# Three stack buffers in place of two for the 8-wide-head attentions, each loaded from DRAM two steps ahead

## The chip, the cores and the metric

One core of a Trainium2 chip runs the whole program. The metric is the device time of one execution in microseconds (us); a profile of one execution gives the trace that is read here.

## What is computed

The program is a stack of twelve sublayers over x, 2 sequences of 1024 tokens, 128 wide. Two of them are the attentions that the change touches; the rest (experts, product keys, a delta rule, quantized feed-forward, a 64-wide-head attention) is left as it is. Cut to what matters:

```python
# L1_attn: 16 heads of 8, causal
q, k = _rope(_rms_norm(q, q_norm_w), _rms_norm(k, k_norm_w), cos, sin)
attn = softmax(where(causal, einsum('bhqd,bhkd->bhqk', q, k) * HEAD_DIM ** -0.5, -inf))
out = einsum('bhqk,bhkd->bhqd', attn, v);  return out @ w_proj.T
# L3_attn: 16 heads of 8, causal, another softmax
a = clip(where(causal, scores, -inf), -100, 100);  e = exp(a - max(a))
p = e / (sum(e) + 1e-6) + 1e-8;  p = p / sum(p)
```

## The kernel before

`attn_small` computes both attentions, with `rope` true for the first (called attention 1 below) and false for the second (attention 3). Each engine runs its own instruction list in order, and semaphores join them.

**Prologue.** q and k are projected in eight units of 512 tokens (four per sequence) and each is split into three bf16 pieces, so that sums of nine products of pieces keep float32 accuracy. The pieces go to DRAM (`store_pieces`, SyncE, L788) through two on-chip buffers: unit n may be split by ScalarE (L1024) only when the store of unit n-2 has landed. GpSimd meanwhile fills the constant rows of the tile `stack` (L1089 to L1092) and signals `stack_ready`; SyncE waits for that between the first half of the stores and the first load.

**Steps.** There are eight steps: two sequences by four groups of four heads. A step needs its group's pieces in `stack`, 72 rows of 9 terms by 8 dimensions, for q and for k. `load_stack` (L798) brings them with 18 DMAs, each of 8 rows. `stack` has two buffers, and step li uses buffer li % 2.

In step li, TensorE forms the scores of step li in 32 slots m (`scores`, L912, slot m = key block j, head g), ScalarE exponentiates them (L1078; in attention 3 VectorE clips them first, L1248), and TensorE mixes them with v (`mix`, L927, after every fourth slot). Between these slots TensorE forms the *next* step's scores in row form (`row_scores`, L877) and VectorE takes their maxima (L1183). Row scores start at slot 0 in attention 1 and at slot 4 in attention 3, and end at slot 23. The maxima of the next step then travel to DRAM and back into row 96 of the stack (`move_max`, L804 and L806), and the next step's first score waits for them (`max_loaded`).

So step li reads two buffers: its own, and that of step li + 1 for the row scores. SyncE's part of a step is

```python
sp.wait_ge(s("mixed"), (li + i0) * JT)
load_stack(li + 1, 1 - u)
...
move_max(li + 1, 1 - u)
```

where the wait is for the last mix of step li - 1, the last reader of buffer 1 - u. The load of step li + 1 thus starts when step li starts.

Of the kernel before, what the change touches and what calls it, by code (L numbers as in the profile page):

```python
# [17 lines left out]
BF16 = mybir.dt.bfloat16  # L18
# [3 lines left out]
P = 128  # L22
B, T, D = 2, 1024, 128
N = B * T
CH = 512
# [18 lines left out]
DH, GROUPS = 8, 4  # L44
JT = T // P
# [645 lines left out]
PIECES = 3  # L691
TERMS = PIECES * PIECES
MAXROW = 96
HG = 4
# [4 lines left out]
def attn_small(k, L, rep):  # L699
# [12 lines left out]
    TC = CH // P  # L712
    FIRST, LAST = 0 if rope else HG, (JT - 2) * HG
    KL = 16 * 2 * TERMS
    with ExitStack() as ctx:
        w_in = k.sb(ctx, "as_win", [P, 3, P])
        w_out = k.sb(ctx, "as_wout", [P, P])
        pick = k.sb(ctx, "as_pick", [P, HG * (DH + 1)])
        o_tok = k.sb(ctx, "as_otok", [P, JT, P])
        rden = k.sb(ctx, "as_rden", [P, JT, HG, 1])  # L720
        stack = k.sb(ctx, "as_stack", [P, 2, 2, HG, T], BF16)
        v_all = k.sb(ctx, "as_vall", [P, STEPS8, JT, HG, 32])
        v = k.sb(ctx, "as_v", [P, 2, JT, P])
        mx = k.sb(ctx, "as_mx", [P, 2, HG, JT])
# [6 lines left out]
        if rope:  # L731
            full = k.sb(ctx, "as_full", [P, 2, CH])
            rest = k.sb(ctx, "as_rest", [P, 2, CH])
            piece = k.sb(ctx, "as_piece", [P, 2, PIECES, CH], BF16)
            table = k.sb(ctx, "as_table", [P, 2, T])
            nw = k.sb(ctx, "as_nw", [P, 2])
            nws = k.sb(ctx, "as_nws", [P, 2])
            turn = k.sb(ctx, "as_turn", [P, 2, CH])
            qkn = k.sb(ctx, "as_qkn", [P, 2, CH])
        else:  # L740
            maxsel = k.sb(ctx, "as_maxsel", [P, P], BF16)
            floor = k.sb(ctx, "as_floor", [P, HG, T])
            efloor = k.sb(ctx, "as_efloor", [P, HG, T])
            later = k.sb(ctx, "as_later", [P, JT, P])
            clipped = k.sb(ctx, "as_clipped", [P, 2, T])
            vsum = k.sb(ctx, "as_vsum", [P, STEPS8, HG, DH])
            weight = k.sb(ctx, "as_weight", [P, JT, HG, 1])
            smooth = k.sb(ctx, "as_smooth", [P, JT, HG, DH])

            full = floor[:, 0, :].rearrange("p (a n) -> p a n", a=2)  # L750
            rest = floor[:, 1, :].rearrange("p (a n) -> p a n", a=2)
            piece = floor[:, 2:4, :].rearrange("p a n -> p (a n)")[:, 0:PIECES * CH].bitcast(BF16)\
                .rearrange("p (a z n) -> p a z n", a=2, z=PIECES)
# [21 lines left out]
        with nc.Block() as block:  # L775
            @block.sync
            def _(sp):
                sp.dma_start(w_in[:].rearrange("p z m -> p (z m)"), d[src + "_win"]).then_inc(s("win_loaded"), 16)
                sp.dma_start(w_out[:], d[src + "_wout"]).then_inc(s("wout_loaded"), 16)
                sp.dma_start(pick[:], d["pick"]).then_inc(s("wout_loaded"), 16)  # L780
                if rope:
                    sp.dma_start(table[:].rearrange("p z t -> p (z t)"), d["rope"]).then_inc(s("table_loaded"), 16)
                    sp.dma_start(nw[:], d["a1_nw"]).then_inc(s("table_loaded"), 16)
                def store_pieces(lo, hi):
                    for n in range(lo, hi):
                        z, c = UNIT[n]
                        sp.wait_ge(s("pieces"), u0 + n + 1)
                        sp.dma_start(k.pieces[z][:, :, c * CH:(c + 1) * CH].rearrange("a p t -> p a t"), piece[:, n % 2])\  # L788
                            .then_inc(s(f"pieces_stored_{n % 2}"), 16)
                    for par in range(2):  # L790
                        sp.wait_ge(s(f"pieces_stored_{par}"), 8 * (u0 + hi))

                def load_stack(li, u):
                    grp, b = li % GROUPS, li // GROUPS
                    for term in range(TERMS):
                        for z, p in ((q_of, term // PIECES), (k_of, term % PIECES)):
                            view = k.pieces[z][p].rearrange("(q g r) t -> q r g t", q=GROUPS, g=HG)
                            sp.dma_start(stack[term * DH:(term + 1) * DH, u, z],  # L798
                                         view[ds(grp, 1), :, :, ds(b * T, T)].rearrange("a r g t -> (a r) g t"))\
                                .then_inc(s("stack_loaded"), 16)  # L800

                def move_max(li, u):
                    sp.wait_ge(s("mpieces"), li + i0 + 1)
                    sp.dma_start(k.maxima.rearrange("a (n i) -> n a i", i=P), mpiece[:]).then_inc(s("max_stored"), 16)  # L804
                    sp.wait_ge(s("max_stored"), 16 * (li + i0) + 16)
                    sp.dma_start(stack[MAXROW:MAXROW + PIECES, u, q_of].rearrange("p g t -> p (g t)"), k.maxima)\  # L806
                        .then_inc(s("max_loaded"), 16)

                def step(li, u, first=False, last=False):
                    if not last:  # L810
                        sp.wait_ge(s("mixed"), (li + i0) * JT)
                        load_stack(li + 1, 1 - u)
                    if not last:
                        move_max(li + 1, 1 - u)

                store_pieces(0, HALF)
                sp.wait_ge(s("stack_ready"), rep + 1)
                load_stack(0, 0)
                store_pieces(HALF, UNITS)
                move_max(0, 0)  # L820
                drive(step)

            @block.tensor
            def _(pe):
# [44 lines left out]
                def row_scores(li, u, n):  # L869

                    t, g, lo, hi = STRETCHES[n]
                    end = (t + 1) * P
                    if n == 0:
                        pe.wait_ge(s("stack_loaded"), KL * (li + i0) + KL)
                    if n >= 2:
                        pe.wait_ge(s("max"), (li + i0) * NS + n - 1)
                    mm = nc.tensor.matmul(k.bank[:, 4 + n % 2, 0:hi - lo], stack[0:TERMS * DH, u, q_of, g, t * P:end],  # L877
                                          stack[0:TERMS * DH, u, k_of, g, lo:hi], start=True, stop=True)
                    if hi == end:
                        mm = nc.tensor.matmul(k.bank[:, 4 + n % 2, t * P - lo:end - lo], k.ident16[:], k.maskn16[:],  # L880
                                              start=False, stop=True, skip_group_check=True)
                    mm.then_inc(s("rowscores"), 1)
# [9 lines left out]
                def floors(li, u, g):  # L892

                    if g >= 1:
                        pe.wait_ge(s("floor"), li * HG + g)
                    for c in range(2):
                        mm = nc.tensor.matmul(SIDE[:, c * CH:(c + 1) * CH], maxsel[0:MAXROW + PIECES, :],
                                              stack[0:MAXROW + PIECES, u, q_of, g, c * CH:(c + 1) * CH], start=True, stop=True)
                    mm.then_inc(s("minus_max"), 1)

                def scores(li, u, m):

                    j, g = divmod(m, HG)
                    if m >= 2:
                        if rope:
                            pe.wait_ge(s("exp"), (li + i0) * SLOTS + m - 1)
                        else:
                            pe.wait_ge(s("scores_read"), li * SLOTS + m - 1)
                    out = pairs[m % 2]
                    for c in range(j // 4, 2):  # L910
                        lo = max(c * CH, j * P)
                        nc.tensor.matmul(out[:, lo:(c + 1) * CH], stack[0:MAXROW + PIECES, u, k_of, g, j * P:(j + 1) * P],  # L912
                                         stack[0:MAXROW + PIECES, u, q_of, g, lo:(c + 1) * CH], start=True, stop=True)
                    nc.tensor.matmul(out[:, j * P:(j + 1) * P], k.ident16[:], k.maskt16[:],  # L914
                                     start=False, stop=True, skip_group_check=True).then_inc(s("scores"), 1)

# [169 lines left out]
            def _(pool):  # L1086
                g_ = nc.gpsimd

                g_.memset(stack[64:96], 0.0)  # L1089
                for u in range(2):  # L1090
                    g_.memset(stack[96:128, u, q_of], 0.0)
                    r = g_.memset(stack[96:128, u, k_of], 1.0)  # L1092
                r.then_inc(s("stack_ready"), 1)
# [38 lines left out]
            def _(dve):  # L1132
                vec = nc.vector
                if not rope:
                    vec.memset(maxsel[0:96], 0.0)
                    vec.memset(maxsel[96:128], 1.0)
                    vec.memset(later[:, JT - 1, :], 0.0).then_inc(s("floor_ready"), 1)
                norm_dve(k, dve, L)
                if rope:
                    dve.wait_ge(s("table_loaded"), 32)  # L1140
                    vec.tensor_scalar(nws[:, 0:1], nw[:, 0:1], SCALE, None, ALU.mult)
# [1226 lines left out]
```

## Time and profile before

| | before |
|---|---|
| median of 3 runs | 4230.3 us (4224.77 to 4232.13) |
| the profiled execution | 4233.0 us |
| its span, first to last instruction | 4230.9 us |
| TensorE busy / VectorE busy / ScalarE busy | 3329.7 / 2327.4 / 1597.4 us |
| mean granted share of the TensorE clock | 0.849 |
| steps of attention 1 in the trace | from about 1940 to 2434 us |
| steps of attention 3 in the trace | from about 3560 to 4160 us |

Busy shares are means over twelve unlike sublayers; the two attentions have to be read in their own stretches. A granted clock of 1.00 is 2.4 GHz and of 0.50 is 1.2 GHz. What stands in brackets behind an instruction of a timeline is how long its engine sat idle before it and which event ended that.

### The profile page before, as it was taken

To read this page: it belongs to the slowest core of one execution; us is meant where nothing else is said; L and a number is where in the kernel's file an instruction comes from. 1 tells how busy PE (TensorE), PEld (TensorE's weight loads), DVE (VectorE), ACT (ScalarE), POOL (GpSimd) and SP (SyncE) were. 2 spreads that over 40 slices of the span, in tenths; PEclk is the share of its full clock that TensorE was granted. 3 is DMA by queue.
4 is the path that set the end of the run, shared out by engine and by line. 5 is a ranking of instruction groups with operands and counts; after the bars stand their busy time and mean duration, and the time that the engine had idled before them with its cause. 6 is when DMAs were issued, how large, how long until landed. Compare 5 with 4: busy or idle time off the path is not lost. (4 is left out here: it accounts for less than half of the span.)

```text
span 4230.9 us, 44462 instructions
## 1 busy us (share of the span) xinstructions
PE 3329.7 (79%) x15826; PEld 1753.7 (41%) x15826; DVE 2327.4 (55%) x5795; ACT 1597.4 (38%) x2280; POOL 795.6 (19%) x602
## 2 busy tenths in 40 slices
PE   6777889999987777655657768997599985776777
PEld 4777633333336777422323344443244432222223
DVE  6888656667668887164434313334533334665664
ACT  4544445555546444222323322222122232333334
POOL 2566200000005654430000031110011133000000
PEclk8899999999998899776777878998799985666768
DMA  2000000000000000211110021000000002011000
GB/s 86 1 1 1 20 0 1 0 1 1 1 10 1 1 1 21 70 49 20 16 24 12 13 72 58 0 0 4 25 21 0 0 21 40 12 19 17 12 13 15
DMA packets 44537, 72.16 MB, mean 17 GB/s; under 512 B 13253, under 2 KB 30571, under 8 KB 42404
## 3 DMA queue, kind: packets, MB, share of 16 engines
q1 hardware_dynamic: 41780, 66.04, 6.6%
q0 software_dynamic: 2560, 3.58, 0.3%
q8 instruction: 114, 1.87, 0.2%
q14 instruction: 83, 0.68, 0.1%
HBM read 58.29 MB, written 17.78 MB: 18 GB/s over the span
## 5 line engine op out<-in xcount | busy, mean ns | idle before, releaser
L1993 PE MATMUL banks<-sq,pr_e 128*128 128x128 f32 x4096 | 523.7, 296 | 170.6 <-DVE pr_e L2195 170.6
L1993 PEld LDWEIGHTS banks<-sq,pr_e 128*128 128x128 f32 x4096 | 518.7, 212 | 176.7 <-issue 176.7
L2121 POOL TENSOR_TENSOR pr_pair<-pr_sims 128x1024 f32<-128x1024 f32 x256 | 481.1, 1912 | 350.7 <-DVE pr_e L2195 350.0
L877 PE MATMUL banks<-as_stack 72*128 72x512 bf16 (+3 forms) x768 | 293.3, 423 | 300.8 <-DMA as_stack<-pieces_k 198.7
L1183 DVE TENSOR_REDUCE as_mx<-banks 128x1 f32<-128x512 f32 (+3 forms) x512 | 290.3, 586 | 325.3 <-PE banks L880 251.0
L2087 ACT ACTIVATE banks<-pr_pair,pr_shift 128x1024 f32<-128x1024 f32 x256 | 283.3, 1114 | 329.6 <-DVE pr_e L2195 274.8
L564 ACT ACTIVATE a_e<-banks,a_shift,a_length 128x1024 f32<-128x1024 f32 x256 | 294.3, 1200 | 253.1 <-PE banks L436 253.1
L2195 DVE SCALAR_TENSOR_TENSOR pr_e<-pr_pair,pr_best,banks 128x1024 f32<-128x1024 f32 x256 | 317.8, 1272 | 46.6 <-ACT banks L2087 44.6
L1078 ACT ACTIVATE as_e<-as_clipped 128x1024 f32<-128x1024 f32 (+7 forms) x256 | 171.4, 680 | 323.9 <-DVE as_clipped L1248 323.9
L877 PEld LDWEIGHTS banks<-as_stack 72*128 72x128 bf16 x768 | 83.9, 112 | 495.6 <-DVE as_mx L1183 192.9
L912 PE MATMUL banks<-as_stack 99*128 99x512 bf16 (+3 forms) x768 | 256.1, 399 | 39.4 <-DMA as_stack<-maxima 16.2
L1078 ACT ACTIVATE as_e<-banks 128x1024 f32<-128x1024 f32 (+7 forms) x256 | 160.5, 649 | 325.7 <-PE banks L914 324.8
L1747 DVE TENSOR_TENSOR m_h<-m_g,banks 128x512 f32<-128x512 f32 (+1 forms) x208 | 142.5, 686 | 239.8 <-ACT m_g L1660 239.8
L436 PE MATMUL banks<-a_unit,a_keys 64*128 64x512 f32 x1024 | 257.1, 621 | 15.1 <-ACT a_e L564 13.9
L1248 DVE SCALAR_TENSOR_TENSOR as_clipped<-banks,as_floor 128x1024 f32<-128x1024 f32 (+7 forms) x256 | 189.5, 753 | 132.2 <-PE banks L914 111.1
L449 PE MATMUL banks<-a_e,a_v 128*64 128x512 f32 x1024 | 248.3, 605 | 0.0
L1681 POOL TENSOR_TENSOR xT<-xT,m_wy 128x512 f32<-128x512 f32 x72 | 91.2, 1266 | 769.4 <-DVE m_wy L1756 768.3
L647 DVE TENSOR_TENSOR a_esum<-a_esum,a_e 128x1024 f32<-128x1024 f32 x192 | 222.5, 1215 | 11.7 <-ACT a_e L564 11.7
L1621 PE MATMUL banks<-xn,m_w 128*128 (+1 forms) x416 | 222.2, 616 | 6.1 <-DVE m_h L1747 3.9
L1660 ACT ACTIVATE m_g<-banks 128x512 f32<-128x512 f32 (+1 forms) x208 | 123.5, 595 | 247.5 <-PE banks L1622 247.5
L1622 PE MATMUL banks<-xn,m_w 128*128 (+1 forms) x416 | 214.5, 597 | 0.0
L927 PE MATMUL banks<-as_e,as_v 128*32 128x512 f32 (+3 forms) x1536 | 208.6, 666 | 0.3 <-ACT as_e L1078 0.3
(325 smaller groups left out, 4887.5 us busy)
## 6 DMA issues: line engine op xcount, KB each, us to landing
as_stack<-pieces_q SPq DMA_DIRECT2D x144, 64.0 KB
as_stack<-pieces_k SPq DMA_DIRECT2D x144, 64.0 KB
m_w<-m_w SPq DMA_DIRECT2D x4, 2048.0 KB
m_w<-m_w SPq DMA_DIRECT2D x4, 1504.0 KB, 7.8
m_w<-m_w SPq DMA_DIRECT2D x2, 1664.0 KB, 13.7
m_sent<-m_empty SPq DMA_DIRECT2D x2, 1560.0 KB, 12.6
m_taken<-m_sent SPq DMA_DIRECT2D x16, 195.0 KB, 4.3
m_back<-m_got SPq DMA_DIRECT2D x8, 256.0 KB, 3.8
```

What stands on the lines that cost most here:

```text
L436: mm = nc.tensor.matmul(k.bank[:, 2 * h + c, :], keys[rows, it % 2, j * P:(j + 1) * P], unit[rows, it % 2, c * CH:(c + 1) * CH], start=Tru ...
L449: mm = nc.tensor.matmul(k.bank[cols, 4 + c, :], v[:, b * JT + j, p * P + 64 * h:p * P + 64 * h + 64], e[:, n % RING, h, c * CH:(c + 1) * C ...
L564: nc.scalar.activation(e[:, n % RING, h, :], SCORE[h], ACT.Exp, bias=shift[:, head + h:head + h + 1], scale=length[:, it // PAIRS * JT + j ...
L647: vec.tensor_tensor(esum[:, it % 2, h, :], before, e[:, n % RING, h, :], ALU.add).then_inc(s("esum"), 1)
L877: mm = nc.tensor.matmul(k.bank[:, 4 + n % 2, 0:hi - lo], stack[0:TERMS * DH, u, q_of, g, t * P:end], stack[0:TERMS * DH, u, k_of, g, lo:hi ...
L912: nc.tensor.matmul(out[:, lo:(c + 1) * CH], stack[0:MAXROW + PIECES, u, k_of, g, j * P:(j + 1) * P], stack[0:MAXROW + PIECES, u, q_of, g, ...
L1078: nc.scalar.activation(e[:, j % 2 * HG + g, j * P:], x[:, j * P:], ACT.Exp).then_inc(s("exp"), 1)
L1183: vec.tensor_reduce(to, k.bank[:, 4 + n % 2, 0:hi - lo], AX.X, ALU.max).then_inc(s("max"), 1)
L1993: mm = nc.tensor.matmul(k.bank[:, 4 + ec // 4, (ec % 4) * P:(ec % 4 + 1) * P], e[:, u, h, ec * P:(ec + 1) * P], diag[:, u, h, :], start=h ...
L2087: nc.scalar.activation(k.two_banks(2 * (h % 2)), pair[:, h % RING].rearrange("p a b -> p (a b)"), ACT.Exp, bias=shift[:, u, h:h + 1]).then ...
L2121: g.tensor_tensor(pair[:, h % RING], a, b, ALU.add).then_inc(s("pairs"), 1)
L2195: v.scalar_tensor_tensor(out=e[:, u, h, :], in0=pair[:, h % RING].rearrange("p a b -> p (a b)"), scalar=best[:, u, h, TOPK - 1:TOPK], in1= ...
```

## The change

`stack` gets three buffers (step li uses buffer li % 3). Step li now loads the pieces of step li + 2, after the same wait, and steps 0 and 1 are both loaded in the prologue, ahead of the second half of the stores. The completion counts go to two semaphores, one for even and one for odd steps. The third buffer's room comes from attention 3, where `later` and `clipped` now lie in `k.sq` and `k.std`; so the memset of `later` moves behind the normalization. GpSimd has a third buffer to fill.

```diff
+    STACKS = 3
-        stack = k.sb(ctx, "as_stack", [P, 2, 2, HG, T], BF16)
+        stack = k.sb(ctx, "as_stack", [P, STACKS, 2, HG, T], BF16)
...
-            later = k.sb(ctx, "as_later", [P, JT, P])
-            clipped = k.sb(ctx, "as_clipped", [P, 2, T])
+            later = k.sq[:].rearrange("p c n -> p (c n)")[:, 0:JT * P].rearrange("p (j m) -> p j m", j=JT)
+            clipped = k.std[:].rearrange("p c n -> p (c n)").rearrange("p (a t) -> p a t", a=2)
...
-                def load_stack(li, u):
+                def load_stack(li):
+                    u = li % STACKS
...
-                                .then_inc(s("stack_loaded"), 16)
+                                .then_inc(s(f"stack_loaded_{li % 2}"), 16)
...
                 def step(li, u, first=False, last=False):
+                    if li + 2 < STEPS8:
+                        sp.wait_ge(s("mixed"), (li + i0) * JT)
+                        load_stack(li + 2)
                     if not last:
-                        sp.wait_ge(s("mixed"), (li + i0) * JT)
-                        load_stack(li + 1, 1 - u)
-                    if not last:
-                        move_max(li + 1, 1 - u)
+                        move_max(li + 1)
 
                 store_pieces(0, HALF)
                 sp.wait_ge(s("stack_ready"), rep + 1)
-                load_stack(0, 0)
+                load_stack(0)
+                load_stack(1)
                 store_pieces(HALF, UNITS)
-                move_max(0, 0)
+                move_max(0)
                 drive(step)
...
                     if n == 0:
-                        pe.wait_ge(s("stack_loaded"), KL * (li + i0) + KL)
+                        pe.wait_ge(s(f"stack_loaded_{li % 2}"), KL * ((li + i0) // 2 + 1))
...
                 g_.memset(stack[64:96], 0.0)
-                for u in range(2):
+                for u in range(STACKS):
                     g_.memset(stack[96:128, u, q_of], 0.0)
                     r = g_.memset(stack[96:128, u, k_of], 1.0)
```

On SyncE, at the end of the prologue of attention 1 before the change, the nine pairs of loads of step 0 stand between the two halves of the stores (pieces_q and pieces_k are the DRAM copies of the pieces of q and k):

```order
L788 DMA pieces_q<-as_piece 128x3x512 x2
L788 DMA pieces_k<-as_piece 128x3x512 x2
L798 DMA as_stack<-pieces_q 8x4x1024
L798 DMA as_stack<-pieces_k 8x4x1024
...
L788 DMA pieces_q<-as_piece 128x3x512 x2
L788 DMA pieces_k<-as_piece 128x3x512 x2
L804 DMA maxima<-as_mpiece 32x3x128
L806 DMA as_stack<-maxima 3x4096
```

After, on the same engine, eighteen pairs stand there; and at the end of the attention, where the last step has nothing more to load, two maxima follow each other:

```order
L789 DMA pieces_q<-as_piece 128x3x512 x2
L789 DMA pieces_k<-as_piece 128x3x512 x2
L800 DMA as_stack<-pieces_q 8x4x1024
L800 DMA as_stack<-pieces_k 8x4x1024
...
L789 DMA pieces_q<-as_piece 128x3x512 x2
L789 DMA pieces_k<-as_piece 128x3x512 x2
...
L807 DMA maxima<-as_mpiece 32x3x128
L809 DMA as_stack<-maxima 3x4096
L807 DMA maxima<-as_mpiece 32x3x128
L809 DMA as_stack<-maxima 3x4096
```

The stores of the second half moved behind eighteen further DMAs.

On GpSimd, at the start of either attention before the change:

```order
L1089 MEMSET as_stack 32x16384
L1091 MEMSET as_stack 32x4096
L1092 MEMSET as_stack 32x4096
L1091 MEMSET as_stack 32x4096
L1092 MEMSET as_stack 32x4096
L1095 MEMSET as_vall 128x8192
L1097 MEMSET as_vall 128x256
```

And after, on the same engine:

```order
L1093 MEMSET as_stack 32x24576
L1095 MEMSET as_stack 32x4096
L1096 MEMSET as_stack 32x4096
L1095 MEMSET as_stack 32x4096
L1096 MEMSET as_stack 32x4096
L1095 MEMSET as_stack 32x4096
L1096 MEMSET as_stack 32x4096
L1099 MEMSET as_vall 128x8192
```

The first memset is half as long again and two more follow, all ahead of `stack_ready`.

## Rows read from the trace of the kernel before

**Rows 1.** The costliest groups: busy us, mean ns, idle before, releaser.

```profile
L877 PE MATMUL banks<-as_stack 72*128 72x512 bf16 (+3 forms) x768 | 293.3, 423 | 300.8 <-DMA as_stack<-pieces_k 198.7
```

**Rows 2.** Who waited for stack, 1930 to 2440 us: us in total, times.

```profile
PE banks L877: 121.8, 7
```

**Rows 3.** Who waited for stack, 3550 to 4175 us.

```profile
PE banks L877: 76.9, 7
```

**Rows 4.** Timeline of PE, attention 1, step 2: start us, us.

```profile
2066.50 0.22 PE L914 MATMUL banks<-maskt,ident 128*128 128x128 bf16 x1
2084.63 0.29 PE L877 MATMUL banks<-as_stack 72*128 72x128 bf16 x1 [17.90 <-DMA as_stack<-pieces_k]
...
2103.59 0.50 PE L912 MATMUL banks<-as_stack 99*128 99x256 bf16 x2
```

**Rows 5.** Timeline of SP in the same step.

```profile
2065.12 0.27 SPq L798 DMA_DIRECT2D as_stack<-pieces_q  x1
```

**Rows 6.** DMA issues on the page: times, KB each.

```profile
as_stack<-pieces_q SPq DMA_DIRECT2D x144, 64.0 KB
```

**Rows 7.** Windows: length, busy by engine, granted clock, DMA share, GB/s.

```profile
2072.00:2076.00 4.00, 0.00 (x0) 0.00 (x0) 0.00 (x0) 0.00 (x0) 0.00 (x0) 0.50 0.53 66
```

**Rows 8.** Timeline of DVE, attention 1, step 2, and attention 3, steps 0 and 6.

```profile
2085.06 0.51 DVE L1183 TENSOR_REDUCE as_mx<-banks 128x1 f32<-128x128 f32 x2 [18.71 <-PE banks L880]
...
3578.55 0.51 DVE L1183 TENSOR_REDUCE as_mx<-banks 128x1 f32<-128x128 f32 x2 [6.98 <-PE banks L880]
...
4063.35 0.51 DVE L1183 TENSOR_REDUCE as_mx<-banks 128x1 f32<-128x128 f32 x2 [10.33 <-PE banks L880]
```

**Rows 9.** Timeline of ACT, attention 3, step 2.

```profile
3740.69 0.95 ACT L1078 ACTIVATE as_e<-as_clipped 128x896 f32<-128x896 f32 x1 [9.29 <-DVE as_clipped L1248]
```

**Rows 10.** Windows of attention 1: PE, PEld, DVE, ACT, POOL busy, clock, DMA.

```profile
2085.00:2103.00 18.00, 18.00 (x84) 10.27 (x81) 7.93 (x18) 6.74 (x7) 0.00 (x0) 0.50 0.00 0
2104.00:2130.00 26.00, 22.39 (x164) 8.47 (x162) 18.49 (x37) 11.86 (x22) 0.00 (x0) 1.00 0.01 2
2404.00:2413.00 9.00, 7.24 (x52) 3.81 (x54) 0.78 (x2) 7.12 (x8) 0.00 (x0) 1.00 0.01 2
```

**Rows 11.** Timeline of PE: first scores of three steps, and slot 8 of step 7.

```profile
2134.20 1.03 PE L912 MATMUL banks<-as_stack 99*128 99x512 bf16 x2 [2.92 <-DMA as_stack<-maxima]
...
2335.48 0.61 PE L912 MATMUL banks<-as_stack 99*128 99x512 bf16 x2 [1.05 <-DMA as_stack<-maxima]
...
2403.70 0.61 PE L912 MATMUL banks<-as_stack 99*128 99x512 bf16 x2 [1.22 <-DMA as_stack<-maxima]
...
2413.59 0.50 PE L912 MATMUL banks<-as_stack 99*128 99x256 bf16 x2
```

**Rows 12.** A window of attention 3, step 2, slots 4 to 7 after the wait.

```profile
3738.00:3748.00 10.00, 9.10 (x43) 3.59 (x43) 5.97 (x12) 4.63 (x5) 0.00 (x0) 0.50 0.01 2
```

**Rows 13.** Timeline of POOL, prologue of attention 3.

```profile
3458.84 13.74 POOL L1089 MEMSET as_stack<- 32x16384 bf16 x1 [52.22 <-POOLq L247]
3472.62 3.51 POOL L1091 MEMSET as_stack<- 32x4096 bf16 x1
```

**Rows 14.** Timeline of SP: first load of either prologue, stores behind it.

```profile
1861.67 0.30 SPq L798 DMA_DIRECT2D as_stack<-pieces_q  x1
...
3491.43 0.30 SPq L798 DMA_DIRECT2D as_stack<-pieces_q  x1
...
3498.45 0.91 SPq L788 DMA_DIRECT2D pieces_q<-as_floor  x2
```

**Rows 15.** Timeline of ACT: the split of unit 6 in either prologue.

```profile
1890.73 0.62 ACT L1024 CAST as_piece<-as_full 128x512 bf16<-128x512 f32 x1 [6.13 <-DVE as_full L1162]
...
3511.86 0.62 ACT L1024 CAST as_floor<-as_floor 128x512 bf16<-128x512 f32 x1 [15.77 <-DMA pieces_q<-as_floor]
```

**Rows 16.** Timeline of DVE: the same clip beside a load and without one.

```profile
3719.88 1.22 DVE L1248 SCALAR_TENSOR_TENSOR as_clipped<-banks,as_floor 128x1024 f32<-128x1024 f32 x1 [0.40 <-ACT as_floor L1053]
...
4124.56 1.22 DVE L1248 SCALAR_TENSOR_TENSOR as_clipped<-banks,as_floor 128x1024 f32<-128x1024 f32 x1 [0.41 <-ACT as_floor L1053]
```

More of the change, by code:

```diff
@@ L799, in load_stack, with move_max @@
                                          view[ds(grp, 1), :, :, ds(b * T, T)].rearrange("a r g t -> (a r) g t"))\
-                                .then_inc(s("stack_loaded"), 16)
-                def move_max(li, u):
+                                .then_inc(s(f"stack_loaded_{li % 2}"), 16)
+                def move_max(li):
+                    u = li % STACKS
                     sp.wait_ge(s("mpieces"), li + i0 + 1)
@@ L873, in row_scores @@
                     if n == 0:
-                        pe.wait_ge(s("stack_loaded"), KL * (li + i0) + KL)
+                        pe.wait_ge(s(f"stack_loaded_{li % 2}"), KL * ((li + i0) // 2 + 1))
                     if n >= 2:
                         pe.wait_ge(s("max"), (li + i0) * NS + n - 1)
-                    mm = nc.tensor.matmul(k.bank[:, 4 + n % 2, 0:hi - lo], stack[0:TERMS * DH, u, q_of, g, t * P:end],
-                                          stack[0:TERMS * DH, u, k_of, g, lo:hi], start=True, stop=True)
+                    mm = nc.tensor.matmul(k.bank[:, 4 + n % 2, 0:hi - lo], stack[0:TERMS * DH, li % STACKS, q_of, g, t * P:end],
+                                          stack[0:TERMS * DH, li % STACKS, k_of, g, lo:hi], start=True, stop=True)
                     if hi == end:
@@ L897, in floors @@
                         mm = nc.tensor.matmul(SIDE[:, c * CH:(c + 1) * CH], maxsel[0:MAXROW + PIECES, :],
-                                              stack[0:MAXROW + PIECES, u, q_of, g, c * CH:(c + 1) * CH], start=True, stop=True)
+                                              stack[0:MAXROW + PIECES, li % STACKS, q_of, g, c * CH:(c + 1) * CH], start=True, stop=True)
                     mm.then_inc(s("minus_max"), 1)
@@ L911, in scores @@
                         lo = max(c * CH, j * P)
-                        nc.tensor.matmul(out[:, lo:(c + 1) * CH], stack[0:MAXROW + PIECES, u, k_of, g, j * P:(j + 1) * P],
-                                         stack[0:MAXROW + PIECES, u, q_of, g, lo:(c + 1) * CH], start=True, stop=True)
+                        nc.tensor.matmul(out[:, lo:(c + 1) * CH], stack[0:MAXROW + PIECES, li % STACKS, k_of, g, j * P:(j + 1) * P],
+                                         stack[0:MAXROW + PIECES, li % STACKS, q_of, g, lo:(c + 1) * CH], start=True, stop=True)
                     nc.tensor.matmul(out[:, j * P:(j + 1) * P], k.ident16[:], k.maskt16[:],
@@ L1136, in _ @@
                     vec.memset(maxsel[96:128], 1.0)
+                norm_dve(k, dve, L)
+                if not rope:
                     vec.memset(later[:, JT - 1, :], 0.0).then_inc(s("floor_ready"), 1)
-                norm_dve(k, dve, L)
                 if rope:
```

## The prediction

> **What bounds the kernel now.** I read the page's costliest groups first, since the two attentions are a fraction of the program and the shares over the whole span say nothing of them. The group to find is the row scores of the next step (L877): of 300.8 us that TensorE sat idle before them, 198.7 ended with a load of the stack [rows 1]. The view of who waited for that tile splits this into seven waits of attention 1, 121.8 us together [rows 2], and seven of attention 3, 76.9 us [rows 3]. The eighth step of either has no row scores and no wait.
>
> Second, one step as a timeline. In step 2 of attention 1 TensorE does its first score, ends at 2066.7 and stands for 17.90 us until the load lands [rows 4]. The load was first issued at 2065.12 [rows 5], so 19.5 us pass from issue to use. It is bound by its transfer: 18 DMAs of 64 KB [rows 6] are 1.18 MB, and at the 66 GB/s of the wait [rows 7] this takes 17.9 us. During that window no engine is busy at all [rows 7]. VectorE was idle 18.71 us before its first maximum [rows 8].
>
> Third, the stretches behind the wait. After it the granted clock is 0.50, the 1.2 GHz level, and TensorE is busy without a gap, 18.00 of 18 us; from about 2103 it is 1.00, with 22.39 of 26 us [rows 10]. So the wait costs twice: its own length, and slots 0 to 7 at half clock.
>
> In attention 3 the wait lies between slots 4 and 5, and VectorE and ScalarE still have a backlog when it begins: in the seven steps VectorE is idle from 6.98 us (step 0) to 10.33 us (step 6) [rows 8], 62.6 us in all by the seven gaps, and ScalarE 9.29 us in step 2 [rows 9].
>
> **The change part by part.**
>
> *The waits.* The load of step li + 2 starts where that of step li + 1 started before, and is wanted a whole step later. A step of attention 1 without its wait and at full clock would last some 41 to 44 us (12 for slots 0 to 7, below; 27 for the rest, from 2103.59 to the next boundary [rows 4, 10]; 1.0 to 2.9 of waiting for the maxima [rows 11]), and the load is done after 19.5. All 14 waits should go. In attention 1 nothing lies beside the wait, so it counts in full: 121.8. In attention 3 the backlog counts against it: between ScalarE's idle time and VectorE's 62.6 I take 60; the bounds are 49 (seven times the shortest gap) and 76.9.
>
> *The clock in attention 1.* Slots 0 to 7 with the first mix now take 18.96 us, from 2084.63 to 2103.59 [rows 4], at 1.2 GHz. If the wait is gone the level at the step's start decides. The first scores of step 3 took 1.03 us, those of steps 6 and 7 0.61 [rows 11]; the other steps' read 0.60 or 0.61 too, except step 0's, so five of the seven steps concerned begin at 2.4 GHz. How long do slots 0 to 7 take there? Half of 18.96, 9.5 us, is the floor, as TensorE was busy throughout. Step 7 shows 9.89 us (2403.70 to 2413.59 [rows 11]) at 1.00 without row scores, paced by ScalarE, 7.12 of 9 us [rows 10]. VectorE's 7.93 us of maxima [rows 10] must be added beside that, in a chain of two banks, so I take 12: a gain of 7 in five steps, 35. Bounds: 0 (the clock falls anyway) and 7 × 9.5 = 66.
>
> The Trainium skill, "TensorE: Matmul & The Clock Gate", section "HAM oscillation — how this bites in real kernels", says that a DMA wait between bursts of matmuls lets the clock fall, that each burst then starts cold, and that the loss is half of the throttled time. By that rule the term would be an estimate of 66 and the time 31 us lower; the trace agrees on the fall (0.50 behind the wait), but step 7 shows other engines setting the pace at full clock.
>
> *The clock in attention 3.* Slots 4 to 7 behind the wait run at 0.50 with TensorE busy 9.10 of 10 us and VectorE 5.97 [rows 12]. VectorE and ScalarE share the pace there and the clock falls in mid-step anyway, so I take 5 us over seven steps, between 0 and 21 (3 a step).
>
> *The prologues* pay. GpSimd's memsets grow from 13.74 to 20.6 us (half as long again) and from four to six of 3.51 us [rows 13]: 41.7 us, so `stack_ready` comes at 3458.84 + 41.7 = 3500.5 in attention 3, 9.1 us after the first load was issued before, 3491.43 [rows 14]. In attention 1 the first load is at 1861.67 [rows 14], long after its memsets, so this is hidden there by the slower projection.
>
> Then the second load stands ahead of the stores of units 4 and 5. Before, the stores issued at 3498.45 behind one load [rows 14] kept ScalarE 15.77 us waiting, until 3511.86 [rows 15], 20.4 us after the load's first issue. With two loads that is 20.4 + 17.9 = 38.3 us. In attention 3: 3500.5 + 38.3 = 3538.8, 27.0 later than now. In attention 1: 1861.67 + 38.3 = 1900.0, against the split of unit 6 at 1890.73 [rows 15], which waited for VectorE: 9.3 later. Behind that split stand the last differences, the copies of v and the first row scores, which all move with it. Together 36; at best 9 (the stores pass the second load), at worst 45 (the stores' issue, some 0.9 us, and their landing spread as well, and the memset of v late too).
>
> The Trainium skill, "DMA: Bandwidth & Descriptors", section "Queues, rings and completion order", speaks against the change here: a DMA engine takes descriptors of a queue in ring order, so a store behind two loads waits for both. Were it otherwise, the sum would be 27 us lower; the trace shows the order for one load, none with two.
>
> *Elsewhere nothing.* The two semaphores take the place of one with as many waits. `later` and `clipped` are the same operations at other addresses. On SyncE the wait for the last mix has only the next maxima queued behind it, which are ready a step later; the load is done by then.
>
> Sum: 121.8 + 35 + 60 + 5 - 36 = 186. From the profiled execution's 4233.0 us (span 4230.9) this gives 4047; the median of the three runs is 2.7 lower, so I forecast **4044 us**.
>
> **The rivals.**
>
> *The clock isn't regained* (17%). The wait for the maxima at each boundary drops the clock, as at step 3 [rows 11], or the row scores at 2.4 GHz leave TensorE too many gaps. Then the 35 and the 5 fall away: 4084. For it: attention 3, where the clock is mostly low in mid-step. Against it: 26 us at 1.00 with the same gaps [rows 10].
>
> *More comes back* (13%). Slots 0 to 7 at their floor in six steps (57 in place of 35), attention 3 by its VectorE gaps and three a step from its clock (23 more): 3999.
>
> *The loads slow what they now run beside* (6%). Until now a load ran beside idle engines. If all worked at half speed while one of the twelve loads inside steps lasts, 9 us each would be lost, 108: 4152. Against it: a clip beside a running load takes 1.22 us, as without one [rows 16].
>
> *The wait stays and the prologue is paid* (4%): slower. If a load took longer than a whole step, TensorE would stand at the same place two steps later and only the 36 us would show: 4266. It decides from a load of about 41 us; the measured 17.9 [rows 6, 7] speak against it. That the change doesn't do what it says is this case.
>
> **How the numbers follow.** The first case has 60% and its own range is 4015 to 4070, by the bounds of attention 3 and of the prologues. The likeliest time is 4044. A range from 3998 to 4095 takes in this case, the second and most of the third, some 85%. A change below 0.2% (8 us) could not be told from none. All cases but the last are faster: 95% faster, 1% same, 4% slower.
>
> **What would show it.** No group of row scores idle behind a load of the stack; the first of slots 0 to 7 within a microsecond behind the first score; steps of attention 1 of 41 to 44 us instead of about 67, with most first scores at 0.6 us; steps of attention 3 some 9 us shorter; the split of unit 6 about 9 us later from its block's start in attention 1 and 27 in attention 3. The prediction is wrong if a wait of the same length appears at the maxima or at the stores, if clips or row scores get longer beside a load, or if slots 0 to 7 still show 0.50.

## The result and the profile after

The changed kernel takes **4058.6 us** (median of 4 runs, 4053.83 to 4063.38) against 4227.53 us of the kernel before in the same comparison: ratio 0.9602, 95% interval 0.9583 to 0.9621. 4044 us was forecast, within 3998 to 4095. The profiled execution took 4055.3 us (span 4053.3), 177.7 less than the one before.

The group of row scores on the page of the changed kernel, where 198.7 us of idle time ended with a load before [rows 1]:

```profile
L881 PE MATMUL banks<-as_stack 72*128 72x512 bf16 (+3 forms) x768 | 280.3, 404 | 112.3 <-DVE as_mx L1188 84.8
```

Who waited for stack in the changed kernel, 1930 to 2310 us (attention 1). The list is complete: no row score (L881) is in it. PEld is TensorE's loading of weights, which here waits for the same maxima as the scores; VectorE waits for the row scores that read the stack:

```profile
DVE as_mx L1188: 54.7, 73
PEld banks L916: 17.6, 8
PE banks L916: 15.4, 8
```

The 121.8 us of [rows 2] are gone. What is left on TensorE (L916) is the wait for the maxima, and the largest wait before the row scores is now that for VectorE to read their bank, 84.8 us where it was 76.6. In attention 3 no row score waits for stack either. The same step as in [rows 4], on PE:

```profile
2032.84 0.60 PE L916 MATMUL banks<-as_stack 99*128 99x512 bf16 x2 [1.06 <-DMA as_stack<-maxima]
2033.28 0.22 PE L918 MATMUL banks<-maskt,ident 128*128 128x128 bf16 x1
2033.34 0.22 PE L881 MATMUL banks<-as_stack 72*128 72x128 bf16 x1
...
2044.93 0.50 PE L916 MATMUL banks<-as_stack 99*128 99x256 bf16 x2
```

The row score follows 0.5 us behind the first score, and slot 8 begins 12.09 us after slot 0, 11.59 us after that row score; before, 18.96 us lay between the row score at the end of the wait and slot 8 [rows 4]. The windows of this step, of slots 0 to 7 of step 5 and of step 7 (length; busy on PE, PEld, DVE, ACT, POOL; clock; DMA share; GB/s):

```profile
2033.00:2045.00 12.00, 11.59 (x89) 6.16 (x88) 7.82 (x19) 7.44 (x8) 0.06 (x1) 1.00 0.54 68
2167.00:2184.00 17.00, 16.81 (x80) 9.45 (x77) 7.41 (x16) 7.09 (x8) 0.00 (x0) 0.52 0.44 60
2255.00:2270.00 15.00, 13.90 (x57) 6.46 (x56) 0.78 (x2) 7.48 (x8) 0.00 (x0) 0.55 0.01 1
```

In step 2 the load runs beside all other work and the clock is 1.00. In step 5 the clock still falls, and in step 7 too, where it was 1.00 before [rows 10].

The prologues, on POOL, SP and ACT (before: [rows 13 to 15]):

```profile
3318.56 20.57 POOL L1093 MEMSET as_stack<- 32x24576 bf16 x1 [52.43 <-POOLq L247]
```

```profile
1861.43 0.31 SPq L800 DMA_DIRECT2D as_stack<-pieces_q  x1
...
3360.03 0.30 SPq L800 DMA_DIRECT2D as_stack<-pieces_q  x1
...
3372.90 6.58 SPq L789 DMA_DIRECT2D pieces_q<-as_floor  x2
```

```profile
1895.52 0.62 ACT L1028 CAST as_piece<-as_full 128x512 bf16<-128x512 f32 x1 [11.15 <-DMA pieces_q<-as_piece]
...
3399.08 0.62 ACT L1028 CAST as_floor<-as_floor 128x512 bf16<-128x512 f32 x1 [43.26 <-DMA pieces_q<-as_floor]
```

In attention 3 ScalarE waits 43.26 us for a store that stands behind two loads; the wait ends 39.05 us after the first of them was issued.

Where the time went, as differences between the starts of four instructions in each trace (us): the first memset of the stack, the first row score, the first score of a step, the last score. "Elsewhere" is the rest of the span.

| trace | attention 1: memset to row score | steps 0 to 6 | step 7 | attention 3: memset to row score | steps 0 to 6 | step 7 | elsewhere |
|---|---|---|---|---|---|---|---|
| before | 108.5 | 463.3 | 27.2 | 62.1 | 562.8 | 33.9 | 2973.2 |
| changed | 113.7 | 308.8 | 32.5 | 89.6 | 497.1 | 35.5 | 2976.0 |
| late load | 108.5 | 453.1 | 27.2 | 71.7 | 558.0 | 33.9 | 2980.4 |
| second load behind | 108.7 | 314.9 | 27.2 | 71.8 | 494.5 | 35.5 | 2975.0 |
| memsets by buffer | 108.6 | 323.7 | 30.9 | 60.7 | 496.6 | 34.0 | 2978.0 |
| with boundary filled | 108.7 | 301.6 | 27.2 | 62.0 | 497.4 | 35.5 | 2974.1 |
| 78 in the wait | 111.7 | 416.8 | 32.3 | 60.5 | 558.9 | 34.0 | 2980.5 |
| all together | 108.5 | 305.6 | 29.3 | 55.0 | 497.5 | 35.5 | 2972.1 |

"Elsewhere" varies by some 8 us between these traces, whose code is the same there, and by 11 over all traces (2969.6 to 2980.5), so terms of 2 or 3 us are not to be read from one trace.

### The profile page after: what moved, and what is told of

It is laid out like the page before. It is cut to its first block and busy times, and to the rows that moved or that the text cites. A ratio compares the mean times of both kernels' runs of the same rounds, so it can differ in the third digit from the quotient of the medians.

```text
span 4053.3 us, 44466 instructions
## 1 busy us (share of the span) xinstructions
PE 3302.3 (81%) x15826; PEld 1736.2 (43%) x15826; DVE 2325.7 (57%) x5795; ACT 1594.4 (39%) x2280; POOL 823.1 (20%) x606
## 5 line engine op out<-in xcount | busy, mean ns | idle before, releaser
L881 PE MATMUL banks<-as_stack 72*128 72x512 bf16 (+3 forms) x768 | 280.3, 404 | 112.3 <-DVE as_mx L1188 84.8
L916 PE MATMUL banks<-as_stack 99*128 99x512 bf16 (+3 forms) x768 | 241.0, 378 | 46.0 <-DVE std L1253 20.8
L1082 ACT ACTIVATE as_e<-std 128x1024 f32<-128x1024 f32 (+7 forms) x256 | 171.2, 679 | 269.9 <-DVE std L1253 269.9
L1253 DVE SCALAR_TENSOR_TENSOR std<-banks,as_floor 128x1024 f32<-128x1024 f32 (+7 forms) x256 | 189.5, 753 | 129.7 <-PE banks L918 107.0
L881 PEld LDWEIGHTS banks<-as_stack 72*128 72x128 bf16 x768 | 79.6, 106 | 301.6 <-DVE as_mx L1188 200.7
## 6 DMA issues: line engine op xcount, KB each, us to landing
m_w<-m_w SPq DMA_DIRECT2D x2, 1664.0 KB, 13.5
```

The costliest lines, as they stand in the source:

```text
L1082: nc.scalar.activation(e[:, j % 2 * HG + g, j * P:], x[:, j * P:], ACT.Exp).then_inc(s("exp"), 1)
```

## The experiments

**The lead alone.** Three buffers, aliases and memsets stay; the load is late again.

```diff
-                    if li + 2 < STEPS8:
+                    if not last:
                         sp.wait_ge(s("mixed"), (li + i0) * JT)
-                        load_stack(li + 2)
+                        load_stack(li + 1)
...
-                load_stack(1)
```

> Three buffers, the aliases and the longer memsets stay, but step li loads step li + 1 again and the prologue loads step 0 alone. If the two-step lead makes the whole gain (my theory), all 14 waits on the stack come back at 16 to 18 us in attention 1 and 8 to 13 us in attention 3, and the only difference from the kernel before is the later first load of attention 3 (memsets 41.7 us long in place of 27.8, about 9 us): 4227.5 + 9 = 4237 us, within 4228 to 4245. If the third buffer or the other place of later and clipped helps by itself (rival: bank or port conflicts fall away), it is under 4215.

Measured 4238.2 us, ratio to the kernel before 1.0032 (1.0019 to 1.0046): 10 us slower. Who waited for stack in attention 1, and then in attention 3:

```profile
PE banks L880: 119.8, 7
...
PE banks L880: 69.5, 7
```

All 14 waits are back, and attention 3's prologue is 9.6 us longer than before (71.7 against 62.1), the share of the longer memsets. The third buffer and the aliases gain nothing by themselves; the lead does. The seven steps of attention 1 are 10.2 us shorter than before in this trace. Of these 6.4 lie in step 3: behind its wait of 16.91 us the clock soon rose again (0.85 from 2152 to 2165 us), and slots 0 to 7 took 13.56 us beside the wait. So a wait need not be paid for twice.

**The second load behind the stores.**

```diff
                 load_stack(0)
-                load_stack(1)
                 store_pieces(HALF, UNITS)
+                load_stack(1)
```

> The changed kernel with the second load of the prologue behind the second half of the stores. If a store is late because two loads stand ahead of it in its queue (theory), the split of unit 6 in attention 3 comes about 20.4 us after the first issue of a load in place of 39.1, so the wait of 43.26 us falls by some 18.7, and in attention 1 the split waits for VectorE again (5 us earlier): 4058.6 - 23.7 = 4035 us. If the stores were late because of the late memsets or because the transfers share the DMA engines whatever their order (rival), the split moves by under 5 us and the time stays at 4050 to 4060. If the second load is now late for step 0's row scores of step 1 (second rival), a wait of 10 us or more on the stack comes back in step 0 and eats half of it.

Measured 4027.1 us, ratio 0.9526 (0.9511 to 0.9540). On ACT, the split of unit 6 in attention 3; the first load was issued at 3354.40:

```profile
3375.38 0.62 ACT L1028 CAST as_floor<-as_floor 128x512 bf16<-128x512 f32 x1 [25.17 <-DMA pieces_q<-as_floor]
```

20.98 us after that issue in place of 39.05, as in the theory; the prologues are 17.8 and 5.0 us shorter. The second load is not late: no row score waits for it. The medians differ by 31.5 us rather than 23.7, the two profiled executions by 25.7: beside the 22.8 us of the prologues, step 7 of attention 1 is 5.4 us shorter, at a clock of 1.00 in this trace, and its steps 0 to 6 are 6.1 us longer. What makes the medians differ by 6 us more is not shown.

**Memsets by buffer**, on top of that.

```diff
-                g_.memset(stack[64:96], 0.0)
                 for u in range(STACKS):
+                    g_.memset(stack[64:96, u], 0.0)
                     g_.memset(stack[96:128, u, q_of], 0.0)
-                    r = g_.memset(stack[96:128, u, k_of], 1.0)
-                r.then_inc(s("stack_ready"), 1)
+                    g_.memset(stack[96:128, u, k_of], 1.0).then_inc(s("stack_ready"), 1)
...
-                sp.wait_ge(s("stack_ready"), rep + 1)
+                sp.wait_ge(s("stack_ready"), STACKS * rep + 1)
                 load_stack(0)
                 store_pieces(HALF, UNITS)
+                sp.wait_ge(s("stack_ready"), STACKS * (rep + 1))
                 load_stack(1)
```

> As the run with the second load behind the stores, and the memsets go buffer by buffer, each with its own signal, so that the first load waits for the first buffer alone (about 14 us of memsets in place of 41.7). Theory: in attention 3 the first load starts when the first stores have landed, some 32.6 us after the block's start as in the kernel before, 8.9 us earlier than in the changed kernel: about 9 us below the run it builds on, 4026 us, and the whole prologue is again as long as before the change (62 us to the first row score). Rival: the memsets of v or the later memsets set the end of the prologue instead; then it is within 3 us of the run that it builds on.

Measured 4021.6 us (4012.3 to 4034.6), ratio 0.9508 (0.9492 to 0.9524). The prologue of attention 3 is 11.1 us shorter (60.7) and no longer than before the change. The medians differ by 5.5 us only, and the two intervals overlap: attention 1 happened to take longer here (323.7 us, by its clock), so the gain is shown in the trace of the prologue and not by the times.

**Work in the wait.** The kernel before, with matmuls in its waits in attention 1; 72 with 72 rows first, then 60 and 78 with 128 rows (first line of the matmul: `k.ident16[:], stack[:, 1 - u, k_of, 0, 0:CH]`).

```diff
                     if n == 0:
+                        if rope and li > 0:
+                            for i in range(72):
+                                nc.tensor.matmul(k.bank[:, 5, :], stack[0:TERMS * DH, 1 - u, q_of, 0, 0:P],
+                                                 stack[0:TERMS * DH, 1 - u, k_of, 0, 0:CH], start=True, stop=True)
                         pe.wait_ge(s("stack_loaded"), KL * (li + i0) + KL)
```

> The kernel before, with 72 extra matmuls (72 rows by 512 columns, results unused) in each of the seven waits of attention 1, between the first score and the wait on the stack: the wait stays as long, but TensorE works in it, about 15.5 of 17.4 us at 2.4 GHz. Theory (the wait costs twice): the granted clock stays 1.00 behind the wait, slots 0 to 7 after it take about 12 us in place of 18.96 in five or more of seven steps, 35 us less: 4227.5 - 35 = 4192 us. Rival (slots 0 to 7 are slow for another reason, the maxima or the exponentials that pace them): no gain, 4222 to 4232, or more where the extra matmuls run at half clock and outlast the load (up to 14 us a step).

Measured 4270.1 us (4238.5 to 4279.2), ratio 1.0113 (1.0094 to 1.0132): far from the theory's number, and the rival's only by its clause on matmuls that outlast the load. The trace is of the fastest of the five executions. On PE, steps 0 and 1:

```profile
1943.52 30.93 PE L876 MATMUL banks<-as_stack 72*128 72x512 bf16 x72
...
2015.01 15.70 PE L876 MATMUL banks<-as_stack 72*128 72x512 bf16 x72
2031.35 0.23 PE L881 MATMUL banks<-as_stack 72*128 72x128 bf16 x1 [0.64 <-DMA as_stack<-pieces_k]
```

In steps 1, 3 and 4 the clock was 1.00 through the matmuls and behind them, and step 1 took 58.6 us in place of 67.1. In steps 0, 2 and 5 the matmuls took 30.2 to 30.9 us, at 0.50, and outlasted the load. In step 6 they took 15.70 us, at 1.00, but the clock was 0.59 in the mean from the row score to slot 8, behind 1.56 us that were left. So the run could not decide by its time.

> As the run with extra matmuls in the seven waits of attention 1, but 60 of them with 128 rows in place of 72 with 72 rows (identity times a part of the stack, results unused). In the run before, the wait stayed at the level at which it began: three steps held 1.00 and had 8.5 to 10 us less, three lay at 0.50, where the 72 matmuls took about 31 us and outlasted the load. Theory (the clock behind the wait depends on what TensorE does in it): with full rows the clock is 1.00 in the wait and behind it in at least five of the seven steps, the 60 take about 13 us there, slots 0 to 7 take 12 us behind the wait: steps of 58 to 60 us in place of 67, 4228 - 50 = 4178 us, within 4165 to 4205. Rival (the clock follows something else, such as a fixed pattern): again mixed steps, 4220 or more.

Measured 4226.8 us, ratio 0.9995 (0.9980 to 1.0011): no gain, as the rival had it. The reason stands on PE, in step 2, and in the windows of the matmuls and of slots 0 to 7:

```profile
2056.15 13.11 PE L876 MATMUL banks<-as_stack,ident 128*128 128x512 bf16 x60
2074.14 0.29 PE L881 MATMUL banks<-as_stack 72*128 72x128 bf16 x1 [4.88 <-DMA as_stack<-pieces_k]
```

```profile
2060.00:2069.00 9.00, 9.00 (x43) 3.99 (x41) 0.00 (x0) 0.00 (x0) 0.00 (x0) 1.00 0.55 66
2075.00:2092.00 17.00, 17.00 (x77) 10.05 (x79) 7.49 (x17) 6.74 (x7) 0.00 (x0) 0.50 0.00 1
```

The clock was 1.00 during the matmuls and 0.50 behind the 4.88 us that were left. It fell in all five steps with 4.42 to 5.27 us left, and held behind 1.48 us (step 0); behind 2.52 us (step 1) it fell for a part, 0.76 from 2012.8 to 2026.9 us, where the next expectation says that it held. Only the number of matmuls had to change to tell the two theories apart.

> As the run with 60 extra matmuls of 128 rows in each wait of attention 1, with 78, which take 17.0 us at full clock in place of 13.1. With 60 the clock was 1.00 while they ran, but 4.4 to 5.3 us of wait were left behind them in five steps, and there it fell to 0.50 for slots 0 to 7; in the two steps with 1.5 and 2.5 us left it held. Theory (an idle wait of some 4 us is enough to lose the clock, and with it some 7 us in slots 0 to 7): with at most 1.5 us left the clock holds in six or seven of the seven waits, steps of 57 to 60 us in place of 67, with the load as late as ever: 4227 - 50 = 4177 us, within 4165 to 4195. Rival (the slots behind a load are slow whatever the clock did): steps of 65 to 68 us as with 60, 4220 to 4235.

Measured 4197.2 us, ratio 0.9922 (0.9896 to 0.9948), 2 us above the range. The same step:

```profile
2062.58 17.00 PE L876 MATMUL banks<-as_stack,ident 128*128 128x512 bf16 x78
2080.11 0.23 PE L881 MATMUL banks<-as_stack 72*128 72x128 bf16 x1 [0.53 <-DMA as_stack<-pieces_k]
```

```profile
2063.00:2079.00 16.00, 16.00 (x76) 7.23 (x75) 0.00 (x0) 0.86 (x1) 0.00 (x0) 1.00 0.51 65
2080.00:2092.00 12.00, 11.67 (x90) 6.36 (x91) 7.75 (x18) 6.53 (x8) 0.00 (x0) 1.00 0.01 1
```

The load is as late as ever, yet the clock holds and the seven steps take 416.8 us in place of 463.3, 6.6 us less each. So the wait does cost twice here, and this is the second price by itself: from the row score to slot 8 step 2 takes 11.24 us, where the kernel before took 18.96. In this trace 5.1 us went in step 7, 3.3 in the prologue and 7.3 elsewhere, which the expectation had left out.

**The step boundaries filled**, on the kernel with memsets by buffer.

```diff
                 def step(li, u, first=False, last=False):
+                    if rope and not first:
+                        for i in range(6):
+                            nc.tensor.matmul(k.bank[:, 5, :], k.ident16[:], stack[:, li % STACKS, k_of, 0, 0:CH],
+                                             start=True, stop=True)
                     pe.wait_ge(s("max_loaded"), 16 * (li + i0) + 16)
```

> The kernel with memsets by buffer and the second load behind the stores, with six extra matmuls of 128 rows by 512 columns (results unused, 1.3 us at full clock) at each of the seven step boundaries of attention 1, ahead of the wait for the maxima, where TensorE stands 1.0 to 2.9 us. Theory (the boundary wait is what drops the clock in steps 1, 3, 5 and 7): slots 0 to 7 of steps 1 to 7 run at 1.00, all steps but 0 and 4 take 41 to 43 us, the eight together 298 to 305 us in place of 315 to 324, and the time is 4021.6 - 18 = 4004 us. Rival (the clock falls through the smaller gaps within slots, or the extra matmuls delay the first scores by as much as they save): 4018 to 4030.

Measured 4008.2 us (4006.2 to 4011.1), ratio 0.9481 (0.9461 to 0.9502); 13.3 us less than its base where 18 were expected. Step 5 and step 7, for comparison with the changed kernel's 0.52 and 0.55:

```profile
2157.00:2170.00 13.00, 11.80 (x90) 6.31 (x90) 7.74 (x18) 7.44 (x8) 0.00 (x0) 1.00 0.53 74
2242.00:2251.00 9.00, 7.24 (x52) 3.95 (x56) 0.78 (x2) 7.06 (x8) 0.00 (x0) 1.00 0.00 0
```

In steps 1 to 7 slots 0 to 7 run at 1.00. The seven steps take 301.6 us and the eighth 27.2, together 25.9 less than in the trace of its base; but that trace is of the slowest of the base's five executions, and against the run with the second load behind the stores the two are 13.3 less.

**The first load on ScalarE's queue** (attention 3 only), on the kernel with memsets by buffer; `load_on_act` is `load_stack` with `act.dma_start`.

```diff
+                    if not rope and n == 6:
+                        for par in range(2):
+                            act.wait_ge(s(f"pieces_stored_{par}"), 8 * (u0 + HALF))
+                        act.wait_ge(s("stack_ready"), STACKS * rep + 1)
+                        load_on_act(0)
```

> The kernel with memsets by buffer and the second load behind the stores, and in attention 3 the first load is issued by ScalarE's queue, behind the split of unit 5, so that no load stands ahead of the stores in SyncE's queue. Theory (the store waits for the load because it stands behind it in one queue): the split of unit 6 waits under 3 us on a store in place of 14.1, the load lands about 55 us after the block's start, the first row score comes then in place of 60.7: 4021.6 - 6 = 4016 us. Rival (the transfers share the DMA engines, so the store still waits for most of the load): the wait stays above 10 us and the time within 3 us of 4021.6.

Measured 4018.7 us (4009.9 to 4023.1), ratio 0.9505 (0.9482 to 0.9527). By its time this is not told apart from its base. In the trace the split of unit 6 no longer waits for a store, and 55.0 us pass from the memset to the first row score in place of 60.7:

```profile
3360.27 0.61 ACT L1030 CAST as_floor<-as_floor 128x512 bf16<-128x512 f32 x1
```

That split proves little by itself: the store that it needs was issued at 3350.15, ahead of the load, whose 18 issues held ScalarE from 3352.10 to 3359.67. The next store, issued on SyncE at 3353.39 beside the running load, tests the theory (KB; us from issue to landing):

```profile
pieces_q<-as_floor SPq DMA_DIRECT2D x1, 384.0 KB, 5.5
```

It landed at 3358.87, while the load's transfers ran on to 3368.5; in the base, with the load ahead in one queue, the two stores took a median of 11.8 us. The store ahead of the load took 2.5 us and the two behind this one a median of 6.7, so the rival has a share: beside a load a store is slower. But this one did not wait for the load.

**Two queues in place of a lead.** The kernel before; in a step, SyncE loads q and ScalarE k, right after its own wait for the last mix.

```diff
+                    if not last:
+                        act.wait_ge(s("mixed"), (li + i0) * JT)
+                        load_keys(li + 1, 1 - u)
                     if not rope:
                         copy_floor(li, 0)
```

> The kernel before, with two buffers and the late load; the nine DMAs of k of each load in a step are issued by ScalarE's queue at the step's start, beside the nine of q by SyncE. The load moved 66 GB/s at a DMA share of 0.53. If one queue sets that rate (theory), two queues bring the load in 9 to 11 us in place of 19.5: waits of 8 to 9 us in attention 1 in place of 17.4 (60 less) and of 1 to 4 in attention 3 (about 50 less), 4115 us, within 4090 to 4140, and part of the gain of the third buffer is to be had without it. If the engines that the 8-row transfers reach set the rate (rival), the waits stay within 2 us and the time is 4215 to 4235.

Measured 4185.5 us, ratio 0.9904 (0.9879 to 0.9930), between the two. Windows within the waits of steps 2 and 3 of attention 1:

```profile
2058.00:2068.00 10.00, 0.00 (x0) 0.00 (x0) 0.00 (x0) 0.00 (x0) 0.00 (x0) 0.50 0.53 75
2122.00:2126.00 4.00, 0.84 (x3) 0.15 (x1) 0.00 (x0) 1.02 (x1) 0.00 (x0) 0.50 0.52 145
```

In five of the seven steps of attention 1 the load was hardly faster, 16.3 to 18.5 us from issue to use where one queue took 19.1 to 20.1: in step 2 18.5 in place of 19.5, at the same DMA share. Two waits were short: step 0, where ScalarE had issued k ahead of time, and step 3, with 145 GB/s; why step 3 differs was not settled. In attention 3 the waits fell to 19.0 us, but ScalarE's nine issues of 0.35 us stand ahead of its floor copies, and in steps 1 to 6 slots 0 to 3 took 12.7 to 13.5 us in place of 6.6 to 7.4. A second queue is no substitute for the lead.

**All together**: memsets by buffer, second load behind the stores, first load of attention 3 on ScalarE's queue, boundaries filled.

> The changed kernel with all that helped: memsets by buffer, the second load of the prologues behind the stores, the first load of attention 3 by ScalarE's queue, and six extra matmuls at each step boundary of attention 1. If the gains add (theory), the prologue of attention 3 takes 55 us from its first memset to the first row score in place of 62, the seven steps of attention 1 298 to 303 us, and the time is 4008.2 - 5 = 4003 us, within 3998 to 4008. If the shorter prologue costs as much elsewhere (rival: the run on ScalarE's queue alone was only 2.9 us below its base), it is 4008 to 4013.

Measured **4001.9 us** (3997.2 to 4005.2), ratio 0.9460 (0.9440 to 0.9481): the fastest version, 57 us below the changed kernel. The gains add, within the range that was expected: 55.0 us in attention 3's prologue, and 305.6 in the seven steps of attention 1, where 298 to 303 were expected.

## Why the prediction was right, point by point

The sum was 186 us; the profiled executions differ by 177.7. By its terms, from the table:

- *The waits*: all 14 are gone, as forecast, and the run with the late load shows that the lead alone removes them.
- *Waits and clock in attention 1*: 121.8 + 35 = 157 forecast, 154.4 measured (463.3 less 308.8). Slots 0 to 7 took 132.5 us beside the waits over seven steps and take 103.1 now: 29 less; 3 more came behind slot 8. The forecast had five steps at 12 us; steps 1, 2 and 6 take 12.1, step 3 13.3, step 4 16.9 with the output projection, all but step 3 beginning at 1.00. Steps 0 and 5 run mostly at 0.50.
- *Which steps gain* was partly wrong, and the count came true by luck. By their first scores steps 1, 2, 4, 5 and 6 were to gain; steps 1, 2, 3, 4 and 6 did, 5.0 to 7.5 us each, and step 5 gained 0.3. Step 0 lost 4.8: in the kernel before, its clock was at 0.50 ahead of the wait but rose soon behind it (0.81 from 1959 to 1970 us), and slots 0 to 7 took 12.77 us beside the wait; now they take 17.53.
- *The second price of a step*: the run with 78 matmuls confirms the mechanism, with 6.6 us a step where 7 was taken. The Trainium skill's rule ("TensorE: Matmul & The Clock Gate", section "HAM oscillation — how this bites in real kernels") has the loss at half of the throttled time, an estimate of 9.5 a step. The trace agrees that a DMA wait costs the clock, in the five steps that began at 1.00, and shows 7.4 in step 2 (18.96 less 11.59). Of the 2.1 us between the two, 0.41 are waits of TensorE for VectorE and ScalarE in these slots; the rest is not explained.
- *Waits and clock in attention 3*: 65 forecast, 65.6 measured (562.8 less 497.1). All 76.9 us of waiting are gone, but slots 4 to 7 take 92.7 us over seven steps where they took 81.1 beside the waits. That VectorE and ScalarE pace them, as the prediction had it, shows in step 2, where the clock is 0.60 (0.50 before [rows 12]) and VectorE and ScalarE are busy 8.49 and 9.14 of 10 us; how the 65.6 split into 60 for the waits and 5 for the clock, no run shows:

```profile
3596.00:3606.00 10.00, 7.33 (x39) 3.05 (x43) 8.49 (x16) 9.14 (x10) 0.00 (x0) 0.60 0.39 62
```

- *The prologues*: 36 forecast, 32.6 measured: 27.4 in attention 3 (27.0 forecast) and 5.2 in attention 1 (9.3). The mis-sized term is the two loads in attention 1: the split came 34.1 us after the first issue, not 38.3. The same two loads and store took 39.05 us in attention 3, near the 38.3; why they were faster here is open. Were a store able to pass the second load, the time would be 27 us lower and the sum of the gains higher; the prediction has the sum lower there. The Trainium skill ("DMA: Bandwidth & Descriptors", section "Queues, rings and completion order") has descriptors of one queue consumed in ring order on each DMA engine. The traces agree: 39.05 us from the first load's issue behind two loads, 20.98 behind one, and a store that lands in 5.5 us with the load in another queue.
- *Missed*: the last steps. They had no load to wait for and were left out of the sum, but they took 5.4 and 1.6 us longer, attention 1's because its clock was 0.55 in this trace. It was 1.00 there, and the step took 27.2 us, with the second load behind the stores and with the boundaries filled.
- *The rivals*: "The clock isn't regained" holds for two steps of seven. "The loads slow what they now run beside" does not hold: slots 0 to 7 take 12.1 us in step 2 beside a load and 12.1 in step 6, which has none. "More comes back" did not, and "the wait stays" fell with the waits.

Left over are 2.8 us elsewhere, within what the traces vary by. What drops the clock at some boundaries and not at others stays open: waits of 1.06 us stood ahead of both step 2, which kept it, and step 7, which lost it. The same holds of the waits for the load: with 72 matmuls in them the clock held behind 1.39 us that were left in step 4 and fell behind 1.56 us in step 6. Filling the boundary kept it in steps 1 to 7 of one trace, and in all of these but step 7 of the version with everything.

## What to carry to other kernels

A transfer that is waited for in every step is worth a further buffer when it is shorter than a step; count beside the wait what the idle time does to TensorE's clock behind it, by comparing the same slots at both levels in the trace. Then look at what the longer lead moves in the prologue: here the second load ahead of the stores and the longer memsets gave back 33 us, and all of it came back by the order of a few lines. A gain that hangs on the clock varies from run to run, so read it by the stretch and not by one time.

## What was not expected of the hardware

- 72 matmuls of 72 rows, without a gap, left the clock at 0.50 for 30.93 us (step 0 of the run with 72); 60 of 128 rows at the same place took 15.68 us, so it rose there. In steps 1, 3 and 4 matmuls of 72 rows held 1.00. The 60 also multiply other operands (an identity), so that the rows make the difference is not shown.
- The DMA share did not tell the bandwidth: 0.53 went with 75 GB/s and 0.52 with 145 in two loads of the same form. That the share is about half in these loads fits a rule of the Trainium skill ("DMA: Bandwidth & Descriptors", section "Why a DMA increments its semaphore by 16 and not by 1"), by which a transfer whose slowest dimension is 8 uses 8 of the 16 DMA engines. No run here changed that dimension.
